# Context attentions: a row's eight pairs as one piece of 4 KB in memory, parts written in two transfers

### Which function is being tuned?

```python
def _L0_xattn_ref(Q, K, V, Wq, bq, Wk, bk, Wv, bv, Wo, bo):
    ...
    NUM_HEADS = 16
    HEAD_DIM = EMBED_DIM // NUM_HEADS
    ...
    q = Q @ Wq.T + bq
    k = K @ Wk.T + bk
    v = V @ Wv.T + bv
    q = q.reshape(B, S, H, Hd).transpose(0, 2, 1, 3)
    ...
    scores = jnp.einsum('bhqd,bhkd->bhqk', q, k) / jnp.sqrt(jnp.float32(Hd))
    attn = jax.nn.softmax(scores, axis=-1)
    out = jnp.einsum('bhqk,bhkd->bhqd', attn, v)
    out = out.transpose(0, 2, 1, 3).reshape(B, S, D)
    return out @ Wo.T + bo
```

### What was edited?

The copies in memory are ordered by half, slot, partition of the half and token within each chunk, and the weights' columns are permuted on the host (`BY_HALF`) so that a row's eight pairs stand next to each other. A read takes, for each of its 48 rows, one piece of 4 KB (8 KB for K's middle chunk) where it took eight of 512 B (1 KB). A part is written by two transfers of 64 partitions where it was one of 128; a chunk's reads wait for six writes in place of three. `rows` in SBUF is laid out by chunk, and the matmuls take their operands at the new places.

```diff
--- before.py
+++ after.py
@@ -803,6 +803,7 @@
     CHUNKS = ([slice(b * S, (b + 1) * S) for b in range(B)],
               [slice(0, S), slice(S, 3 * S), slice(3 * S, TOK)])
     KEY_CHUNK = (0, 1, 1, 2)
+    SLOT_ROWS = range(6)
     names = ("v_ready constant_ready constant_taken bias_added max_ready max_taken shift_high shift_ready shift_turned "
              "shift_taken scores_ready probs_ready mixed_ready mixed_taken sums_inverted mixed_normed "
              "y_ready y_added consts mask_turned values_laid").split()
@@ -818,7 +819,7 @@
             return core.tensor(ctx, "sa_" + name, shape, dt)
 
         parts = sb("parts", [P, 2, 3, TOK], BF16)
-        rows = sb("rows", [P, 2, PAIRS, TOK], BF16)
+        rows = sb("rows", [P, 2, PAIRS * TOK], BF16)
         blocks = sb("blocks", [P, NT, HG, ROW])
         ones = sb("ones", [P, ROW])
         mx = sb("mx", [P, 2, HG, TPB])
@@ -839,10 +840,24 @@
             loads = [(mask_i[:, :, :], w["mask"].rearrange("(t p) k -> p t k", p=P), loaded)]
         wq_s, wk_s, wv_s, wo_s = (held.mats[:, n, :] for n in range(4))
         sel, held_count = held.sel, held.count
-        q_rows, k_rows = rows[:, Q, :, :], rows[:, K, :, :]
         turned = ps[:, PS_TURN, :].bitcast(BF16)
         copies = w["copies"]
         SLOTS = ((slice(0, 3), slice(3, 6, 2), slice(4, 5)), (slice(2, 5), slice(0, 6, 5), slice(1, 2)))
+
+        def of_chunk(side, c):
+
+            cols = CHUNKS[side][c]
+            n = cols.stop - cols.start
+            size = 2 * len(SLOT_ROWS) * HR
+            copy = copies[side, cols.start * size:cols.stop * size].rearrange(
+                "(a j f t) -> a j f t", a=2, j=len(SLOT_ROWS), f=HR)
+            return slice(PAIRS * cols.start, PAIRS * cols.stop), copy
+
+        def tokens_of(side, b, pair, first, last):
+
+            cols = CHUNKS[side][(b, KEY_CHUNK[b])[side]]
+            o = PAIRS * cols.start + pair * (cols.stop - cols.start) + b * S - cols.start
+            return slice(o + first, o + last)
 
         def rest(side, c):
             cols = CHUNKS[side][c]
@@ -857,15 +872,18 @@
                     cols = CHUNKS[side][c]
                     for part in some:
                         sp.wait_ge(*part_cast[side][c](part + 1))
-                        src = parts[:, side, part, cols].unsqueeze(1).to_broadcast([P, 3 - part, cols.stop - cols.start])
-                        sp.dma_start(copies[side][:, SLOTS[side][part], cols], src).then_inc(written[side][c].sem, 16)
+                        for a in range(2):
+                            src = parts[a * HR:(a + 1) * HR, side, part, cols].unsqueeze(1)\
+                                .to_broadcast([HR, 3 - part, cols.stop - cols.start])
+                            sp.dma_start(of_chunk(side, c)[1][a, SLOTS[side][part], :, :].rearrange("j f t -> f j t"), src)\
+                              .then_inc(written[side][c].sem, 16)
 
                 def read(side, c):
-                    cols = CHUNKS[side][c]
-                    sp.wait_ge(*written[side][c](48))
+                    sp.wait_ge(*written[side][c](96))
+                    cols, copy = of_chunk(side, c)
                     for a in range(2):
-                        src = copies[side].rearrange("(i a d) j t -> a (d j) i t", a=2, d=DIM)[a][:, :, cols]
-                        sp.dma_start(rows[a * HR:a * HR + KR, side, :, cols], src).then_inc(rows_loaded[side][c].sem, 16)
+                        src = copy[a].rearrange("j (d i) t -> (j d) (i t)", d=DIM)
+                        sp.dma_start(rows[a * HR:a * HR + KR, side, cols], src).then_inc(rows_loaded[side][c].sem, 16)
 
                 entry.on_sync(sp)
                 write(K, 0)
@@ -994,8 +1012,8 @@
                         for a in range(2):
                             half = slice(a * HR, a * HR + KR)
                             last = pe.matmul(ps[:, 2 * p + a, t * S:(t + 1) * S],
-                                             q_rows[half, pair, b * S + t * P:b * S + (t + 1) * P],
-                                             k_rows[half, pair, b * S:(b + 1) * S],
+                                             rows[half, Q, tokens_of(Q, b, pair, t * P, (t + 1) * P)],
+                                             rows[half, K, tokens_of(K, b, pair, 0, S)],
                                              start=not masked, stop=not masked or t == TPB - 1)
                     last.then_inc(sig["max_ready"].sem, 1)
 
@@ -1029,8 +1047,8 @@
                         for a in range(2):
                             half = slice(a * HR, a * HR + KR)
                             last = pe.matmul(ps[:, PS_SC + a, t * S:(t + 1) * S],
-                                             k_rows[half, pair, b * S + t * P:b * S + (t + 1) * P],
-                                             q_rows[half, pair, b * S:(b + 1) * S],
+                                             rows[half, K, tokens_of(K, b, pair, t * P, (t + 1) * P)],
+                                             rows[half, Q, tokens_of(Q, b, pair, 0, S)],
                                              start=False, stop=t == TPB - 1)
                     last.then_inc(sig["scores_ready"].sem, 1)
 
@@ -2589,6 +2607,7 @@
 
 
 BY_LANE = np.array([(4 * g + h) * 8 + d for h in range(4) for g in range(4) for d in range(8)])
+BY_HALF = [(2 * (p % 8) + p // 64) * 8 + p % 64 // 8 for p in range(128)]
 
 
 def layout(i):
@@ -2600,10 +2619,10 @@
     for s, dim, q, k, v, o in (("L0x", 8, "L0_xattn_Wq", "L0_xattn_Wk", "L0_xattn_Wv", "L0_xattn_Wo"),
                                ("L1x", 8, "L1_xattn_Wq", "L1_xattn_Wk", "L1_xattn_Wv", "L1_xattn_Wo"),
                                ("L2x", 8, "L2_xattn_w_q", "L2_xattn_w_k", "L2_xattn_w_v", "L2_xattn_w_o")):
-        d[s + "_mats"] = np.stack([a[q].T, a[k].T, a[v].T[:, BY_LANE], a[o].T[BY_LANE]], axis=1)
+        d[s + "_mats"] = np.stack([a[q].T[:, BY_HALF], a[k].T[:, BY_HALF], a[v].T[:, BY_LANE], a[o].T[BY_LANE]], axis=1)
     d["L0x_sel"] = np.tile(selector(2, 4, 64), (2, 1))
     for s in ("L0", "L1"):
-        d[s + "x_bias"] = np.stack([a[s + "_xattn_bq"], a[s + "_xattn_bk"]], axis=1)
+        d[s + "x_bias"] = np.stack([a[s + "_xattn_bq"][BY_HALF], a[s + "_xattn_bk"][BY_HALF]], axis=1)
         d[s + "x_bv"], d[s + "x_bo"] = a[s + "_xattn_bv"][BY_LANE].reshape(P, 1), a[s + "_xattn_bo"]
     d["L1x_mask"] = a["mask_1x1xSxS2_ik0"].reshape(S, S)
 
@@ -2750,7 +2769,7 @@
         arrays[f"in_{name}"] = a
         d[name] = nc.dram_tensor(f"in_{name}", a.shape, mybir.dt.from_np(a.dtype), kind="ExternalInput").ap()
     for name in ("L0x", "L1x", "L2x"):
-        d[name + "_copies"] = nc.dram_tensor(f"{name}_copies", (2, P, 6, TOK), BF16, kind="Internal").ap()
+        d[name + "_copies"] = nc.dram_tensor(f"{name}_copies", (2, P * 6 * TOK), BF16, kind="Internal").ap()
     d["L1a_bc"] = nc.dram_tensor("L1a_bc", (2, 32, TOK), FP32, kind="Internal").ap()
     out = nc.dram_tensor("out_x", (TOK, P), FP32, kind="ExternalOutput").ap()
     build(nc, d, out)
```

### What does the profiler show before the change?

The page is one execution under the profiler, slowest core; times in us unless marked ns, Lnnn a source line. Parts: engine busy times, 40 slices in busy tenths (PEclk is TensorE's granted clock), DMA queues, the critical chain, the costliest instruction groups (busy, mean ns, idle before and its releaser), DMA issues. The chain is left out here.

```text
span 1465.0 us, 20954 instructions
## 1 busy us (share of the span) xinstructions
PE 1189.1 (81%) x8056; PEld 671.8 (46%) x8075; DVE 909.3 (62%) x1695; ACT 523.1 (36%) x827; POOL 191.6 (13%) x129
## 2 busy tenths in 40 slices
PE   5799996955556555799999954899999798998997
PEld 4345664311112112533567733346666345665564
DVE  3785668188998998555531278675457753554445
ACT  1464222433332332344343332463227543342321
POOL 0100002006665663100000001000000020000000
PEclk9899997979999999799999975899999999999999
DMA  1701111012433442610100002501110100000111
GB/s 57 173 2 32 33 39 65 4 61 100 143 144 117 142 143 72 146 35 2 38 30 30 30 8 58 116 2 33 38 55 1 56 0 2 1 2 8 38 38 31
DMA packets 61620, 77.73 MB, mean 53 GB/s; under 512 B 6657, under 2 KB 50313, under 8 KB 61394
## 3 DMA queue, kind: packets, MB, share of 16 engines
q1 hardware_dynamic: 61522, 76.40, 17.7%
HBM read 66.16 MB, written 10.22 MB: 52 GB/s over the span
## 5 line engine op out<-in xcount | busy, mean ns | idle before, releaser
L2437 PE MATMUL ps<-mb_hc,ident 128*128 128x512 f32 x256 | 128.4, 624 | 108.5 <-DVE mb_hc L2570 108.5
L2357 POOL TENSOR_TENSOR mb_dbu<-mb_du,mb_b_row 128x1024 f32<-128x1024 f32 x64 | 150.5, 2352 | 165.7 <-DVE ps L2564 88.2
L1199 DVE TENSOR_REDUCE sa_mx<-ps 128x4 f32<-128x1024 f32 x96 | 116.5, 1222 | 68.5 <-PE ps L996 67.9
L2564 DVE TENSOR_TENSOR_SCAN ps<-ps,mb_dbu 128x1024 f32<-128x1024 f32 x64 | 147.1, 2298 | 12.7 <-ACT ps L2502 2.6
L1452 DVE TENSOR_TENSOR ff_hid<-ff_gate,ps 128x512 f32<-128x512 f32 x104 | 71.4, 687 | 116.1 <-PE ps L1401 99.7
L1126 ACT ACTIVATE sa_probs<-ps 128x1024 f32<-128x1024 f32 x96 | 98.3, 1024 | 101.9 <-PE ps L1031 101.9
L2437 PEld LDWEIGHTS ps<-mb_hc,ident 128*128 128x128 f32 x256 | 43.7, 190 | 193.2 <-DVE mb_hc L2570 162.3
L2502 ACT ACTIVATE ps<-mb_delta,mb_a 128x1020 f32<-128x1020 f32 x64 | 71.4, 1115 | 168.3 <-DVE ps L2564 159.9
L1439 ACT ACTIVATE ff_gate<-ps 128x512 f32<-128x512 f32 x104 | 62.0, 597 | 194.1 <-PE ps L1397 194.1
L1413 PEld LDWEIGHTS ps<-ff_ring,ff_hid 128*128 128x128 f32 x832 | 100.6, 192 | 23.4 <-issue 23.4
L1397 PE MATMUL ps<-x_feat,ff_ring 128*128 128x512 f32 x208 | 108.8, 605 | 0.0
(11 more groups left out here) (345 smaller groups left out, 1879.1 us busy)
## 6 DMA issues: line engine op xcount, KB each, us to landing
mb_b_row<-L1a_bc SPq DMA_DIRECT2D x32, 512.0 KB, 4.5
mb_c_row<-L1a_bc SPq DMA_DIRECT2D x32, 512.0 KB, 3.8
ne_ring<-in_L1f_mats SPq DMA_DIRECT2D x8, 512.0 KB, 3.5
ff_ring<-in_L0f_units SPq DMA_DIRECT2D x18, 192.0 KB, 2.3
ff_ring<-in_L3f_units SPq DMA_DIRECT2D x18, 192.0 KB, 2.4
ff_ring<-in_L2f_units SPq DMA_DIRECT2D x16, 192.0 KB, 2.4
sa_rows<-L0x_copies SPq DMA_DIRECT2D x12, 192.0 KB, 4.0
sa_rows<-L1x_copies SPq DMA_DIRECT2D x12, 192.0 KB, 4.1
```

What stands on the lines that cost most here:

```text
L1199: dve.tensor_reduce(mx[:, u % 2, 2 * p:2 * p + 2, :].rearrange("p a t -> p (a t)"), ps[:, 2 * p:2 * p + 2, :].rearrange("p a (t k) -> p (a ...
L2357: pool.tensor_tensor(dbu[:, h, :], du[:, r, h, :], b_row[:, u, :], ALU.mult)\
L2437: last = pe.matmul(ps[:, 4 + 2 * h + n, :], core.ident[:, :], hc[:, h, n * HALF:(n + 1) * HALF], start=False, stop=k // 2 % N == N - 1)
L2564: dve.tensor_tensor_scan(way(HS, r), way(DA, r), way(dbu[:, h, :], r), 0.0, ALU.mult, ALU.add)\
```

### What were the times without the change?

| what | value |
|---|---|
| median of 3 runs | 1464.1 us (1464.09 to 1469.23) |
| the profiled execution | 1466.9 us, span 1465.0 us |
| busy: PE, DVE, ACT, POOL | 1189.1, 909.3, 523.1, 191.6 us |
| `DMA packets` | 61620, 77.73 MB |
| a read of rows, 192 KB, issue to landing | 4.0 us (L0x), 4.1 us (L1x) |
| a load of `ff_ring`, 192 KB, issue to landing | 2.3 us |
| issue of a write on SyncE's queue, min and median | 333 and 472 ns |
| L0x: DMA share, 44 to 47 and 47 to 50 us | 0.95 and 0.93 |
| L0x: granted clock, 53 to 56, 56 to 60, 60 to 64 us | 1.00, 0.84, 0.50 |
| L1x: first reads of Q issued, first scores | 607.04 us, 617.13 us |

### What happened to the run time?

The edit cost 0.74% of the run time.

The changed kernel takes 1477.49 us (median of 4 runs, 1475.76 to 1478.82) against 1464.09 us before (median of 4, 1464.01 to 1469.23). The ratio is 1.0074, with a 95% interval from 1.0056 to 1.0092: 13.4 us slower.

What follows compares the result with a forecast made beforehand. TensorE, VectorE and ScalarE were taken to set the pace. From 1464.1 us, a net gain of 0 to 0.5 us at each of two starts, with 2 us either way for the clock, gave 1463.3 us, range 1459.5 to 1468.0 us.

Steps and rivals of the forecast that it cites:

- Where the change acts: Only TensorE's waits ahead of the first scores count, none in L1x; faster reads can directly give at most 2.7 us.
- What faster reads bring: At the starts of L0x and L2x: 4 KB pieces take 1 us off the landing of Q's first rows.
- What the doubled issues cost: In SyncE's queue before Q's reads: seven more issues at 0.33 us, 2.3 us, of which 0.5 to 1 us charged.
- The slack in L1x: In L1x Q's first reads go out at 607.04 us and scores start at 617.13 us, so there is slack.
- The case against it: SyncE limits, Q's reads leave 2 us later in L0x and L2x, clock lower, end 1468 us; over 0.5% slower: 0.05.
- The allowance of 2 us for the clock behind the gap: Behind TensorE's mostly idle stretch in L0x, a shorter or longer gap may change the granted clock: 2 us either way.

### Why was the prediction wrong?

The main cause of the slowdown: SyncE, which issues all transfers in one order, spends more time on the doubled writes than the casts leave it, so the reads of Q's first chunk leave later and TensorE waits for them ahead of the first scores. The stops are 5.7, 1.8 and 6.1 us (L0x, L1x, L2x) where they were 1.4, 0 and 1.3 us: they grew by 10.9 us, and the first scores come 8.3 us later in all, counted from each stage's first write, of the 13.4 us by which the kernel is slower. The difference of 2.6 us is time that TensorE gained ahead of the stops of L1x and L2x in that trace. With the writes split alone, and memory order and reads as before, the stops were 6.7, 2.5 and 7.1 us and the kernel 9.9 us slower than before. In L0x the growth of 4.3 us has three parts, each from one profile per kernel: the number of issues 2.3 us (as many writes, but of 128 partitions and one slot each: a stop of 3.7 us), their form of 64 partitions 3.0 us (from 3.7 to 6.7 us with split writes alone), and the longer pieces of the reads -1.0 us (from 6.7 to 5.7 us). The full stop needs both number and length: the number alone gives about half of the growth in L0x, and the length alone hardly any, for with half of the writes left out but each still 0.60 us long, the stops were 1.5 and 1.2 us.

Point by point:

- Where the change acts: right, but for L1x, which it held to be free of stops (see below). The prediction said that only TensorE's stops ahead of the first scores count, and that nothing behind them would show. TensorE has no other wait for rows in the changed kernel than one at each of the three starts.
- What faster reads bring: right. It estimated 1 us off the landing of the first rows of Q; it is 1.0, 0.7 and 1.0 us between split writes with short and with long pieces.
- What the doubled issues cost: this step failed. The prediction took a halved write at about the least time of a whole one, 0.33 us, seven more at 2.3 us, and charged only 0.5 to 1 us of it, since part of the 4.42 us for seven writes was waiting for casts. The runs showed 5.15 us more from the first write to the first read of Q in L0x (16.77 us for 11.62). The unit was wrong (0.60 us, not 0.33), and so was the count: twelve writes, not seven, stand ahead of that read from the stage's first, and they became 24. Ten at 0.67 us filled the time up to the first reads, where before SyncE had waited for casts, and fourteen at 0.64 us followed.
- The slack in L1x: 10.1 us lay there between the first read of Q and the first scores, of which landing takes 4 to 5 us. It was taken as enough, on a charge of 0.5 to 1 us. The reads left 18.03 us after the stage's first write, where it was 12.69, and TensorE stopped for 1.8 us. The first scores came only 0.4 us later behind the first write, as the work ahead of the stop was faster in this trace.
- The case against it was the true one: SyncE as the limit. It was priced at 2 us a start, 1468 us in all, and given 5%. The reads left 5.15 us later in L0x. With the delays as measured (8.3 us, or 10.9 us by the stops) it gives 1472.4 to 1475.0 us, still under the measured 1477.5 us.
- The allowance of 2 us for the clock behind the gap: none of it was needed. The granted clock did stay low for longer: from 70 to 74 us it was 0.50, where it was 1.00 before. But from the first scores to the first load of the experts behind L0x it took 76.5 us in both traces. A lower clock there did not make the stage longer.
- What is left open: 2.5 us of the 13.4 are not in the stops, or 5.1 us if the delay from the first write is taken, while with only the writes split the stops grew by 13.6 us, the delay by 10.3 us and the time by 9.9 us. With six of the writes moved behind the first reads of Q they are 3.3, 0.2 and 5.9 us. Before the change has run a single instruction, the traces already lie up to 4.8 us apart, with a granted clock between 0.52 and 0.79 from 20 to 36 us, and one kernel's own runs lie up to 11 us apart (1460.3 to 1471.3 us for the kernel before on one chip). Differences of this size come without the change, and these runs do not settle them.

### What carries over to other kernels?

Count the issues that stand ahead of the transfer that somebody waits for, from the start of the stage, and multiply by the issue time of their own form; what exceeds the time that the producers (here the casts) take anyway goes to the wait. Here 24 writes took 15.6 us to issue, where the reads had left 11.6 us after the first write. The product is only the least: with 24 writes of 128 partitions it was 10.3 us, under the 11.6 us, and the reads still left at 13.7 us, since two reads, the steps between issues and a wait for a cast came on top. Splitting a transfer to make another one's pieces longer trades queue time for landing time: eight times longer pieces gave 1 us at a stop, the split cost 5.3 us (from 1.4 to 6.7 us in L0x). And an order of issues can be the cheaper remedy: moving six writes behind the reads took 2.9 us off a stop.

### What did the hardware show that I had not expected?

- A write of 64 partitions took 607 ns to issue in the median, with either order of memory, and issued back to back 0.60 to 0.62 us whether it fills one, two or three slots; one of 128 partitions and one slot took 432 ns in the same place of the queue. Why the smaller one takes longer isn't settled by these runs.
- Reads whose source is 6 slots by 8 dimensions took 0.70 us to issue and kept a share of about 0.4 of the data engines busy, where the same bytes with 48 even rows took 0.42 us and started the scores 2.3 us sooner.
- In the first attention, the same four matmuls at 12 us took 1.95 to 1.96 us in four traces (the kernel before, and with writes whole in the new layout, with only the writes split, with half of the writes left out) and 3.62 to 3.65 us in three (the changed kernel, with Q's second writes behind the reads, with six whole writes), though the row of 12 to 20 us shows a granted clock of 1.00 in all seven. The cause is open.
